# Swapping the order of two table products: w first, then h, in the last stage of a spectral convolution with whitening

### Which function is being tuned?

```python
x_freq = rfft2(gn(x))
core = einsum('bhixy,hioxy->bhoxy', xf[..., :m_x, :m_y], weight[..., :m_x, :m_y])
x = x + irfft2(out_freq, s=(H, W)) + bias
# layer 2, on v = gn(x): groups of 16 along the last axis
cov = (1 - EPS) * einsum('gmn,gkn->gmk', fg, fg) / denom + EPS * eye
inv_sqrt = solve_triangular(cholesky(cov / denom), eye, lower=True)
x = x + einsum('gmk,gkn->gmn', inv_sqrt, fg)
```

### What does the change do?

For each pair the spectrum is transposed first (`spectrum_turned`), rounded and split in three copies (`c_rounded`, `c_parts`), and multiplied by the w table in a product of 256 columns (`along_w`). ScalarE rounds that result (`t_rounded`) and VectorE forms the rest (`t_rest`). In `turn`, each of the two banks then gets three products of 512 columns with the h table, which is itself split once into a rounded part and a rest: high by high, rest by high, high by rest.

```diff
-            def expand(t, q):
-                pe.wait_ge(*nth("cs_ready", t * 4 + q + 1))
-                pe.wait_ge(*nth("v_split", t * 4 + q - 1))
-                mm(bank[q % 2][0:3 * KW, :], cs[:, q].rearrange("p a b -> p (a b)"), T("hb"),
-                   **one).then_inc(S["v_mm"], 1)
+            def spectrum_turned(t, q):
+                pe.wait_ge(*nth("cs_ready", t * 4 + q + 1))
+                pe.wait_ge(*nth("c_split", t * 4 + q))
+                mm(bank[0][0:3 * KW, 0:P], cs[:, q].rearrange("p a b -> p (a b)"), T("eye"), is_transpose=True,
+                   **one).then_inc(S["ct_mm"], 1)
+            def along_w(t, q):
+                pe.wait_ge(*nth("t_split", t * 4 + q))
+                pe.wait_ge(*nth("c_split", t * 4 + q + 1))
+                mm(bank[1][:, 0:W], c_r[0:3 * KW, q % 2], ey_r[0:3 * KW, :], **one).then_inc(S["t_mm"], 1)
...
-                    pe.wait_ge(*nth("v_split", t * 4 + q + 1))
-                    mm(bank[2 + half][:, :], ey_r[0:3 * KW, P * half:P * half + P], v_r[0:3 * KW, q % 2],
-                       start=False, stop=True, skip_group_check=True).then_inc(S["xt2_mm"], 1)
+                    for i, (ts, hs) in enumerate(((t_h, hb_h), (t_l, hb_h), (t_h, hb_l))):
+                        ins = mm(bank[2 + half][:, :], ts[:, e, P * half:P * half + P], hs[:, :],
+                                 start=False, stop=i == 2, skip_group_check=True)
+                    ins.then_inc(S["xt2_mm"], 1)
...
                 for q in range(4):
+                    if not (last and q >= 2):
+                        spectrum_turned(*((t, q + 2) if q < 2 else (t + 1, q - 2)))
+                    if not (last and q == 3):
+                        along_w(*((t, q + 1) if q < 3 else (t + 1, 0)))
                     turn(t, q)
-                    if q < 2:
-                        expand(t, q + 2)
-                    elif not last:
-                        expand(t + 1, q - 2)
...
-            def high(t, q):
-                act.wait_ge(*nth("v_mm", t * 4 + q + 1))
-                act.wait_ge(*nth("v_split", t * 4 + q - 1))
-                copy(v_h[0:3 * KW, q % 2], bank[q % 2][0:3 * KW, :]).then_inc(S["v_high"], 1)
+            def c_rounded(t, q):
+                act.wait_ge(*nth("ct_mm", t * 4 + q + 1))
+                copy(c_h[0:3 * KW, :], bank[0][0:3 * KW, 0:P]).then_inc(S["c_high"], 1)
+            def t_rounded(t, q):
+                act.wait_ge(*nth("t_mm", t * 4 + q + 1))
+                copy(t_h[:, q % 2], bank[1][:, 0:W]).then_inc(S["t_high"], 1)
...
-            def split(t, q):
-                e, n = q % 2, t * 4 + q
-                dve.wait_ge(*nth("v_high", n + 1))
-                dve.wait_ge(*nth("xt2_mm", 2 * n - 2))
-                v.scalar_tensor_tensor(out=v_r[r3, e], in0=v_h[r3, e], scalar=T("cut_mid", 3 * KW), in1=bank[e][r3, :],
-                                       op0=ALU.mult, op1=ALU.add).then_inc(S["v_split"], 1)
+            def c_parts(t, q):
+                dve.wait_ge(*nth("c_high", t * 4 + q + 1))
+                v.scalar_tensor_tensor(out=c_r[r3, q % 2], in0=c_h[r3, :], scalar=T("cut_mid", 3 * KW),
+                                       in1=bank[0][r3, 0:P], op0=ALU.mult, op1=ALU.add).then_inc(S["c_split"], 1)
+            def t_rest(t, q):
+                dve.wait_ge(*nth("xt2_mm", t * 8 + 2 * q - 2))
+                dve.wait_ge(*nth("t_high", t * 4 + q + 1))
+                v.tensor_tensor(out=t_l[:, q % 2], in0=bank[1][:, 0:W], in1=t_h[:, q % 2],
+                                op=ALU.subtract).then_inc(S["t_split"], 1)
```

More of the change, by code:

```diff
@@ L238, in whiten_kernel @@
         o_sb = sb("o_sb", [P, 4, 4, W])
-        v_h, v_r = sb("v_h", [P, 2, 512], f32r), sb("v_r", [P, 2, 512], f32r)
+        c_h, c_r = sb("c_h", [P, P], f32r), sb("c_r", [P, 2, P], f32r)
+        t_h, t_l = sb("t_h", [P, 2, W], f32r), sb("t_l", [P, 2, W], f32r)
+        hb_h, hb_l = sb("hb_h", [P, 2 * H], f32r), sb("hb_l", [P, 2 * H], f32r)
         ey_h, ey_r = sb("ey_h", [P, W], f32r), sb("ey_r", [P, W], f32r)
@@ L253, in whiten_kernel @@
             ms_mm ms_ready mw_mm mw_ready
-            cs_ready w_scaled w_ready x_re_in0 x_re_in1 x_re_in2 x_re_in3 v_mm ey_in ey_high ey_ready v_high v_split xt2_mm xt2_copied o_begun o_mm o_ready x_re_used0 x_re_used1 x_re_used2 x_re_used3
+            cs_ready w_scaled w_ready x_re_in0 x_re_in1 x_re_in2 x_re_in3 ct_mm ey_in ey_high ey_ready hb_high hb_ready c_high c_split t_mm t_high t_split xt2_mm xt2_copied o_begun o_mm o_ready x_re_used0 x_re_used1 x_re_used2 x_re_used3
             out_stored0 out_stored1 out_stored2 out_stored3""".split()
         HEAD = dict(sync=dict(ps_stored=1),
-                    tensor=dict(x_used0=1, x_used1=1, x_used2=1, x_used3=1, q_half=2, q_mm=2, v_mm=4, xt2_mm=4, o_mm=4,
+                    tensor=dict(x_used0=1, x_used1=1, x_used2=1, x_used3=1, q_half=2, q_mm=2, ct_mm=4, xt2_mm=4, o_mm=4,
                                 x_re_used0=1, x_re_used1=1, x_re_used2=1, x_re_used3=1, xh_mm=2),
@@ L262, in whiten_kernel @@
                                 xh_out1=1, gram_out=1, out_stored0=1, out_stored1=1, out_stored2=1, out_stored3=1),
-                    vector=dict(xw_made=5, v_split=2, d_copied=1, diag_done=1, rot_read=1, q_read=2, o_ready=1),
+                    vector=dict(xw_made=5, c_split=1, t_split=1, d_copied=1, diag_done=1, rot_read=1, q_read=2, o_ready=1),
                     gpsimd=dict(gram_used=2, w_ready=2))
@@ L598, in _ @@
             pe.wait_ge(*nth("mw_ready", 1))
-            def expand(t, q):
+            def spectrum_turned(t, q):
                 pe.wait_ge(*nth("cs_ready", t * 4 + q + 1))
-                pe.wait_ge(*nth("v_split", t * 4 + q - 1))
-                mm(bank[q % 2][0:3 * KW, :], cs[:, q].rearrange("p a b -> p (a b)"), T("hb"),
-                   **one).then_inc(S["v_mm"], 1)
+                pe.wait_ge(*nth("c_split", t * 4 + q))
[5 more added lines that the diff above has]
+                mm(bank[1][:, 0:W], c_r[0:3 * KW, q % 2], ey_r[0:3 * KW, :], **one).then_inc(S["t_mm"], 1)
             def turn(t, q):
+                e = q % 2
                 pe.wait_ge(*nth(f"x_re_in{q}", t * 16 + 16))
@@ L611, in turn @@
                     pe.wait_ge(*nth("xt2_copied", t * 8 + 2 * q + half - 1))
+                    if half == 0:
+                        pe.wait_ge(*nth("t_split", t * 4 + q + 1))
                     for c in range(2):
@@ L654, in _ @@
             pe.wait_ge(*nth("ey_ready", 1))
-            expand(0, 0)
-            expand(0, 1)
+            pe.wait_ge(*nth("hb_ready", 1))
+            spectrum_turned(0, 0)
+            spectrum_turned(0, 1)
+            along_w(0, 0)
             four(0, first=True)
@@ L748, in scaled @@
                      scale=r1[:, ds(t * 4 + q, 1)]).then_inc(S["w_scaled"], 1)
-            def high(t, q):
-                act.wait_ge(*nth("v_mm", t * 4 + q + 1))
-                act.wait_ge(*nth("v_split", t * 4 + q - 1))
-                copy(v_h[0:3 * KW, q % 2], bank[q % 2][0:3 * KW, :]).then_inc(S["v_high"], 1)
+            def c_rounded(t, q):
[4 more added lines that the diff above has]
+                copy(t_h[:, q % 2], bank[1][:, 0:W]).then_inc(S["t_high"], 1)
             def four(t, last=False):
                 for q in range(4):
+                    if not (last and q >= 2):
+                        c_rounded(*((t, q + 2) if q < 2 else (t + 1, q - 2)))
+                    if not (last and q == 3):
+                        t_rounded(*((t, q + 1) if q < 3 else (t + 1, 0)))
                     act.wait_ge(*nth("o_mm", t * 8 + 2 * q - 2))
@@ L762, in four @@
                         scaled(*((t, q + 1) if q < 3 else (t + 1, 0)))
-                    if not (last and q >= 2):
-                        n, m = (t, q + 2) if q < 2 else (t + 1, q - 2)
-                        high(n, m)
+            copy(hb_h[:, :], T("hb")).then_inc(S["hb_high"], 1)
             scaled(0, 0)
-            for q in range(2):
-                high(0, q)
+            c_rounded(0, 0)
+            c_rounded(0, 1)
+            t_rounded(0, 0)
             with act.Fori(0, NP // 4 - 1) as t:
@@ L828, in spectrum_of @@
             def spectrum_of(t, q):
-                pool.wait_ge(*nth("v_mm", t * 4 + q - 3))
+                pool.wait_ge(*nth("ct_mm", t * 4 + q - 3))
                 nc.gpsimd.tensor_copy(cs[:, q], C[:, ds(t * 4 + q, 1)].to_broadcast([P, 3, KW])
@@ L1091, in _ @@
                                    op0=ALU.mult, op1=ALU.add).then_inc(S["ey_ready"], 1)
-            def split(t, q):
-                e, n = q % 2, t * 4 + q
-                dve.wait_ge(*nth("v_high", n + 1))
-                dve.wait_ge(*nth("xt2_mm", 2 * n - 2))
-                v.scalar_tensor_tensor(out=v_r[r3, e], in0=v_h[r3, e], scalar=T("cut_mid", 3 * KW), in1=bank[e][r3, :],
-                                       op0=ALU.mult, op1=ALU.add).then_inc(S["v_split"], 1)
+            dve.wait_ge(*nth("hb_high", 1))
```

(12 more changed lines are left out.)

### What does the profiler show before the change?

The page is one execution under the profiler, slowest core; times in us unless marked ns, Lnnn a source line. Parts: engine busy times, 40 slices in busy tenths (PEclk is TensorE's granted clock), DMA queues, the critical chain, the costliest instruction groups (busy, mean ns, idle before and its releaser), DMA issues.

```text
span 3666.7 us, 208270 instructions
## 1 busy us (share of the span) xinstructions
PE 3063.6 (84%) x84741; PEld 2066.9 (56%) x84741; DVE 2587.4 (71%) x4935; ACT 1637.8 (45%) x3624; POOL 1400.6 (38%) x1690
## 2 busy tenths in 40 slices
PE   4888888888888643256669999999999999999999
PEld 2555555555555433122247777776777777677776
DVE  3988899898888833755556666666666666666666
ACT  1433344333333322100046666666666666666665
POOL 2666666666656511445412222222222222222222
PEclk7999999999999855589989999999999999999999
DMA  9999999999999767189858889888888888888888
GB/s 207 299 296 294 300 301 302 292 299 296 295 287 287 211 84 94 13 283 355 278 187 299 299 299 300 298 299 299 300 298 299 300 299 299 298 301 297 300 299 289
DMA packets 761471, 1002.03 MB, mean 273 GB/s; under 512 B 103728, under 2 KB 464320, under 8 KB 761408
## 3 DMA queue, kind: packets, MB, share of 16 engines
q1 hardware_dynamic: 733760, 917.19, 81.0%
q10 hardware_dynamic: 27648, 83.90, 9.3%
HBM read 639.66 MB, written 361.28 MB: 273 GB/s over the span
## 4 chain that ended last, share of the span: by engine, by line
PE 63%; DVE 14%; issue 12%; DMA 5%; ACT 2%; POOL 2%; SPq 1%; DVEq 1%; POOLq 0%; ACTq 0%; another core or an unknown queue 0%
PE bank L634 15%; PE bank L614 15%; PE bank L604 12%; PE bank L618 7%; DVE reg L881 4%; DMA reg<-gram_d 4%; PE bank L444 4%; PE bank L455 4%; DVE reg L874 3%; DVE gmask L897 3%; PE bank L463 2%; PE bank L541 2%; PE bank L479 1%; ACT xh L670 1%; SPq L310 1%
## 5 line engine op out<-in xcount | busy, mean ns | idle before, releaser
L788 POOL TENSOR_TENSOR reg<-reg 128x512 f32<-128x512 f32 x512 | 752.5, 1471 | 499.1 <-PE bank L455 412.8
L670 ACT ACTIVATE xt_sb<-bank 128x512 f32<-128x512 f32 x1024 | 612.2, 598 | 700.0 <-PE bank L618 661.4
L1107 DVE SCALAR_TENSOR_TENSOR o_sb<-bank,m,mwhit 128x256 f32<-128x256 f32 x2048 | 846.6, 476 | 1.7 <-PE bank L634 1.7
L841 POOL TENSOR_TENSOR wp<-wr,tab 128x256 f32<-128x256 f32 x512 | 326.3, 637 | 1359.4 <-PE bank L634 1353.1
L1098 DVE SCALAR_TENSOR_TENSOR v_r<-v_h,tab,bank 102x512 fp32r<-102x512 f32 x512 | 382.8, 748 | 610.7 <-ACT v_h L670 610.7
L634 PEld LDWEIGHTS bank<-wp,xt_sb 64*64 64x64 f32 x32768 | 524.8, 134 | 398.6 <-issue 398.5
L881 DVE TENSOR_TENSOR reg<-xh 128x128 f32<-128x128 f32 x1024 | 592.3, 617 | 144.2 <-ACT xh L670 130.8
L614 PE MATMUL bank<-tab,reg 128*128 128x128 f32 x4096 | 644.2, 279 | 22.5 <-issue 21.9
L634 PE MATMUL bank<-wp,xt_sb 64*64 64x64 f32 x32768 | 595.1, 221 | 0.8 <-DVE o_sb L1107 0.8
L614 PEld LDWEIGHTS bank<-tab,reg 128*128 128x128 f32 x4096 | 470.3, 140 | 101.8 <-issue 40.9
L604 PE MATMUL bank<-tab,cs 128*102 128x512 f32 x1024 | 525.4, 594 | 1.9 <-DVE ey_r L1090 1.9
(11 more groups left out here) (124 smaller groups left out, 2261.5 us busy)
## 6 DMA issues: line engine op xcount, KB each, us to landing
reg<-in_x_dram SPq DMA_DIRECT2D x256, 1024.0 KB, 8.5
reg<-in_x_dram SPq DMA_DIRECT2D x512, 512.0 KB, 3.9
out_dram<-o_sb SPq DMA_DIRECT2D x512, 512.0 KB, 3.0
xh_d<-xh ACTq DMA_DIRECT2D x128, 512.0 KB
reg<-xh_d SPq DMA_DIRECT2D x128, 512.0 KB, 5.9
gram_d<-gram ACTq DMA_DIRECT2D x64, 256.0 KB
reg<-gram_d SPq DMA_DIRECT2D x64, 256.0 KB, 4.8
spec_d<-psu SPq DMA_DIRECT2D x512, 8.5 KB
```

What stands on the lines that cost most here:

```text
L670: copy = lambda o, i, **k: nc.scalar.activation(o, i, ACT.Copy, **k)
L788: nc.gpsimd.tensor_tensor(out=halves[:, q % 2, 1], in0=x_in[:, 2 * q:2 * q + 2, 0], in1=x_in[:, 2 * q:2 * q + 2, 1], op=ALU.subtract).then ...
L1107: ins = v.scalar_tensor_tensor(out=by_rows(o_sb[:, q, 2 * c:2 * c + 2])[:, rows], in0=bank[4 + 2 * c + rows][:, 0:W].rearrange("p (g w) -> ...
```

### What were the times without the change?

| | |
|---|---|
| time before, median of 3 | 3646.95 us (3641.67 to 3651.32) |
| span of the profiled execution | 3666.7 us |
| TensorE (PE) busy | 3063.6 us, 84% |
| VectorE (DVE) busy | 2587.4 us, 71% |
| ScalarE (ACT) busy | 1637.8 us, 45% |
| GpSimd (POOL) busy | 1400.6 us, 38% |
| h expansion, L604 | 525.4 us busy |
| w products, L618 | 489.1 us busy |
| transposes of x, L614 | 644.2 us busy |
| whitening products, L634 | 595.1 us busy |

### What was expected?

TensorE was taken to bound the last stage: 1.61 us added for 1.33 removed per pair, less a little for overlap, about 0.24 us or 123 us over 512 pairs, giving 3770 us, range 3700 to 3840.

### Faster or slower?

Slower: a run takes 5.1% more time than it did.

The changed kernel takes 3831.81 us (median of 4 runs, 3828.53 to 3838.36); the kernel before takes 3649.14 us beside it. The ratio is 1.0506, with a 95% interval of 1.0488 to 1.0525: slower by 182.7 us, or 0.357 us for each of the 512 pairs.

A forecast was written before the change was run, and what follows sets the result against it.

The forecast's parts named there:

- TensorE as the bound, and no new waits: Last stage: TensorE sets the time, busy 197.47 of 200 us; new hand-overs, issued one or two pairs ahead, open no wait.
- 128 rows instead of 102 should cost nothing: Six new h products in the last stage: 128 rows instead of 102 should not lengthen streaming of 512 columns.
- The sum of 0.28 us a pair: TensorE's work per pair in the last stage: 1.61 us added for 1.33 removed, so 0.28 us more.
- the little that was taken back: Last stage: hidden weight loads and cheaper first x transposes lower the added 0.28 us a pair to about 0.24.
- The way to the other side: Last stage: products 0.215 us, first transposes 0.15 less, two small operations 0.2 together give 3.46 us a pair, 3650 us; faster 0.04.

### Why the prediction came near, and where it was too low

**The main cause.** The last stage is bound by TensorE's instructions, one after another, and the change gives it more of them. Per pair it takes away one expansion of two passes (0.86 us) and two products of 512 columns (0.47 us), and puts in six products of 512 columns (0.69 + 0.70 us), a transpose of the spectrum (0.25) and a w product of 256 columns (0.12), while the first transposes of x fall by 0.15. That is 1.61 for 1.33 us, 0.28 more for each of 512 pairs, or 143 us; the turn of the loop, once in four pairs, adds another 0.28 us and 36 us. Together they are the 179 us by which the last stage grew. Leaving out two of the six products took the kernel from about 3824 us to 3582.6 us, 0.235 us for each product left out, and below the kernel before (3639.8 us on that chip; the changed kernel's 3824 is worked out from this by the measured ratio). Issuing the old expansion twice in the kernel before cost 430 us, 0.84 us for each. Both prices lie wholly on the path. The prices of the transpose and of the w product are read from the chain alone.

**TensorE as the bound, and no new waits: right within a loop trip.** The step said that TensorE sets the time and the new hand-overs open no wait. TensorE is busy for 197.99 us of 200 after the change, and it waited for no other engine there. With two products fewer it was still busy for 197.8 us, while all the hand-overs stood. Whether a hand-over has a part in the longer turn of the loop stays open.

**128 rows instead of 102 should cost nothing: right.** The same six products on 102 rows instead of 128, with the rest left out, gave 3815.7 us against about 3824 us, and a last stage of 1986.8 us against 1981.6. The Trainium skill, in TensorE: Matmul & The Clock Gate, section LDWEIGHTS, says of the loading of weights that it goes by columns and not by the contraction dimension; the trace agrees, with three products at 0.69 to 0.70 us and weight loads recorded at 188 to 192 ns on either number of rows. The same page of the Trainium skill, section Back-to-back issue gap, gives about 216 ns for an isolated product of 512 columns and about 131 ns in a sustained stream. The trace has 0.235 us for one in a row of three, near the first and far from the second, and the measurement decides.

**The sum of 0.28 us a pair, and the little that was taken back: the sum was right within a trip, the discount wrong.** The prediction first added up to 0.28 us a pair, then took 0.04 back, to 0.24: products in a row would hide each other's weight loads, and the first x transposes would shed part of their 0.59 us. Three products in a row cost 0.69 to 0.70 us, three times 0.235, so nothing was hidden beyond what the old ones already hid. The first x transposes did shed 0.15 us, but the spectrum transpose, priced at 0.11 us, took it over and costs 0.25. With the spectrum transpose and the w product moved between the two banks, the transpose took 0.11 and the x transposes 0.59 again. The term belongs to the place beside the whitening products and not to the operation. The discount was worth 0.04 x 512 = 20 us.

**The turn of the loop: missing from the sum.** The prediction priced the pair within a trip alone. Across the turn a pair took 0.25 us longer before and takes 0.53 us longer now, 0.28 x 128 = 36 us. With the spectrum transpose and the w product moved between the two banks, so that a trip begins with the x transposes again, the extra fell to 0.32 to 0.35 us and the kernel to 3803.2 us, 21 us less. Most of what the change added at the turn is thus the price of having the small operations first behind the branch. There the changed kernel waits 0.15 us, and the spectrum transpose, the w product and the x transposes behind them take 0.04, 0.15 and 0.18 us longer than elsewhere. Whether the fetching of instructions or the waits and register steps between the small products do it wasn't separated, and neither was the cause of the 0.07 to 0.10 us that stayed.

**The total.** 0.24 x 512 = 123 us was forecast and 182.7 us measured: 20 us of the difference is the discount, 36 us the loop turn, and the 4 us left are within the spread of the runs. Both terms were missed on the same side. The predicted 3770 us was low by 62 us, and the measured 3831.8 us stands near the upper end of the range of 3700 to 3840; the prediction had no term for the loop turn, so that its range still held the measured time is in part luck. The way to the other side (products at half a pass of the expansion, 0.215 us, the x transposes 0.15 us cheaper, and the two small operations at 0.2 together) didn't come about: the x transposes did get cheaper, but the products cost 0.235 us and the two small operations 0.37, as the transpose took over the 0.15.

### What carries over to other kernels?

Where one engine is full, as TensorE is here, a rearranged computation is worth the sum of its instructions' own steps, and the chain of waits gives these steps before anything is built: six products at 0.235 us don't pay for one expansion at 0.86 and two products at 0.47 together. Give no discount for overlap that the old rows already had, and ask of each saving which instruction inherits the cost. And add the pair across the turn of the loop to the sum: here the small dependent operations were cheaper in the middle of the loop body than first behind the branch, by 21 us.

### What did the runs show that was not expected?

- Around the 64 whitening products, on blocks of 64 x 64, TensorE spends about 0.15 us beyond their own 1.09 us; what causes it wasn't tested. The chain puts it on whatever comes first behind them: the x transposes at 0.59 instead of 0.44, or the spectrum transpose at 0.25 instead of 0.11. By starts, about 0.1 us of it lies ahead of them: the whitening products start 0.32 us behind the last 512-column product, where x transposes start 0.24 us behind one. The kernel before pays it too.
- The turn of the loop costs TensorE 0.25 us in the kernel before, where x transposes stand behind it, and 0.53 us in the changed one, where a single transpose and a w product do; with the x transposes first again it costs 0.32 to 0.35 us. All trips end with the same 64 whitening products.
- The records of three products in a row last 0.478, 0.392 and 0.395 us, yet the chain charges 0.235 us to each, and leaving out two of six gave back just that: a record's length holds much that overlaps with the next, and is not the cost of adding one.
